# Mixer of an AdaLN transformer block: routing counts moved to the end of TensorE's step, row positions one step later, the scaled l3 first on GpSimd

## The diff under test

On VectorE the low half of zT and the residual with its statistics come first in the step, then the positions of the group five back (before: four back), then the first gating, the output residual, scale, shift and gate product of the group four back, the other gatings, and at the end the score sums, y times ga, and the marks. TensorE makes the counts at the end of its step. GpSimd begins its step with l3 times ga, raises the two roots to the power one after the other, each with its own semaphore, and scatters the group five back; the mixer has one step more. ScalarE normalises zm ahead of the second norm and behind its first gelu. Outside the mixer's steps, the first loads of the mixer are issued behind those of y and x2 for group 1, the load of the experts' weights goes from step 2 to step 7, and in the set-up VectorE makes 5 of the 16 pole diagonals, TensorE sums the filter in one go, and VectorE copies it out after set-up step 1 (before: 3).

```diff
@@ -304,7 +304,7 @@
 
         FIRST_MOD = (bank[2], bank[3])
         pole_sum = bank[4][:, 0:length]
-        POLES_FIRST = 12
+        POOL_FIRST, POOL_END = 5, 11
 
...
@@ -327,7 +327,7 @@
             with engine.Fori(first // 4, NG // 4) as h:
                 for i in range(4):
                     step(h * 4 + i, i, True)
-            for s in range(NG, NG + 4):
+            for s in range(NG, NG + 5):
                 step(s, s % 4)
...
@@ -456,33 +456,33 @@
             for i in range(STAGES):
                 sp.wait_ge(y_out[i], 16 * NCG // STAGES)
             sp.dma_start(y_now[0][:, :], y_dram.ap()[:, 0:GT]).then_inc(yx2_in[0], 16)
-            load_xin(0, 0)
-            load_ga(0, 0)
-            load_cs(0, 0)
-
             def step(s):
-                if s == 2:
+                if s == 7:
                     sp.dma_start(raw_sb[:, 2 * ff:], raw[:, 2 * ff:]).then_inc(S["ups_in"], 16)
                     sp.dma_start(down_raw[:, :], downs).then_inc(S["down_in"], 16)
                 if s + 1 < NG:
                     wait(sp, "yx_s", s)
                     for t, d in ((y_now, y_dram), (x2_now, x2_dram)):
                         sp.dma_start(t[(s + 1) % 2][:, :], d.ap()[:, ds((s + 1) * GT, GT)]).then_inc(yx2_in[(s + 1) % 2], 16)
+                if s == 0:
+                    load_xin(0, 0)
+                    load_ga(0, 0)
+                    load_cs(0, 0)
                 if 2 <= s <= NG:
                     wait(sp, "gay_s", s - 2)
                     wait(sp, "l3g_s", s - 2)
                     load_ga(s - 1, (s - 1) % 2)
                     wait(sp, "l3_mm", (s - 2) * SEQ)
                     load_xin(s - 1, (s - 1) % 2)
-                if 2 <= s < NG + 2:
-                    if s >= 2 + ROW_SETS:
-                        sp.wait_ge(sorted_out[s % 2], ALL * ((s - 2 - ROW_SETS) // 2 + 1))
-                    load_gb(s - 2, (s - 2) % ROW_SETS)
-                if 2 <= s <= NG:
-                    wait(sp, "h2_s", s - 2)
-                    load_cs(s - 1, (s - 1) % 2)
-
-            for s in range(NG + 2):
+                if 3 <= s < NG + 3:
+                    if s >= 3 + ROW_SETS:
+                        sp.wait_ge(sorted_out[(s - 3) % 2], ALL * ((s - 3 - ROW_SETS) // 2 + 1))
+                    load_gb(s - 3, (s - 3) % ROW_SETS)
+                if 4 <= s < NG + 3:
+                    wait(sp, "h2_s", s - 4)
+                    load_cs(s - 3, (s - 3) % 2)
+
+            for s in range(NG + 3):
                 step(s)
 
             for i in range(2):
...
@@ -620,9 +620,18 @@
 
                 if has(s, 2, loop):
                     gelu(0)
+                if has(s, 1, loop):
+                    wait(act, "trZ", s - 1)
+                    hold(act, "rms2_s", s)
+                    for j in range(TILES):
+                        i = act.activation(znorm[:, j * P:(j + 1) * P], tok(s - 1, j), ACT.Copy, scale=rms2[:, j:j + 1])
+                    i.then_inc(S["znorm_s"], 1)
                 if has(s, 2, loop):
                     gelu(1)
                     gelu(2)
+                if has(s, 1, loop):
+                    act.wait_ge(S["trZ"], s)
+                    act.activation(zT[0][:, :], bank[1][:, :], ACT.Copy).then_inc(S["zT_hi"], 1)
                 if has(s, 3, loop):
                     act.wait_ge(S["nmr_s"], s - 2)
                     wait(act, "h2_s", s - 3)
@@ -630,14 +639,6 @@
                         i = act.activation(cent[:, j * P:(j + 1) * P], row_part(rows[(q - 3) % 4], ROW, X1, X1 + P)[:, j, :], ACT.Identity,
                                            scale=rstd2[:, j:j + 1], bias=nmr[:, j:j + 1])
                     i.then_inc(S["xhat_s"], 1)
-                if has(s, 1, loop):
-                    wait(act, "trZ", s - 1)
-                    hold(act, "roots_s", s)
-                    for j in range(TILES):
-                        i = act.activation(znorm[:, j * P:(j + 1) * P], tok(s - 1, j), ACT.Copy, scale=rms2[:, j:j + 1])
-                    i.then_inc(S["znorm_s"], 1)
-                    act.wait_ge(S["trZ"], s)
-                    act.activation(zT[0][:, :], bank[1][:, :], ACT.Copy).then_inc(S["zT_hi"], 1)
                 if has(s, 0, loop):
                     hold(act, "y2_s", s + 1)
                     for j in range(TILES):
...
@@ -708,6 +709,8 @@
 
             dve.tensor_scalar(row(0), m[:, P:2 * P], 1.0, None, ALU.add)
             dve.tensor_copy(row(1), m[:, 0:P]).then_inc(S["mod01_ready"], 1)
+            for n in range(POOL_END, poles):
+                dve.tensor_scalar(pole_diag[n], ident, C("residues")[:, n:n + 1], None, ALU.mult).then_inc(S["diag_dve"], 1)
 
             def other_modulations():
 
@@ -832,9 +835,8 @@
                 if s == 0:
                     scale_win()
                 elif s == 1:
+                    filter_rows()
                     other_modulations()
-                elif s == 3:
-                    filter_rows()
 
             dve.wait_ge(S["mvar1"], 1)
             phase1(dve, step, setup_part)
...
@@ -871,60 +873,66 @@
                     dve.wait_ge(yx2_in[q % 2], loaded(s, q % 2, 32))
                     wait(dve, "outp", s)
                     dve.tensor_tensor(yx[:, :], y_now[q % 2][:, :], x2_now[q % 2][:, :], ALU.mult).then_inc(S["yx_s"], 1)
+                if has(s, 2, loop):
+                    dve.wait_ge(S["zT_hi"], s - 1)
+                    low_part(zT, bank[1], "zT_lo")
+                if has(s, 3, loop):
+                    if has(s, 7, loop):
+                        dve.wait_ge(sorted_out[1 - q % 2], loaded_all(s - 7, 1 - q % 2))
+                    dve.wait_ge(S["gay_s"], s - 2)
+                    x1_half(0)
+                    x1_half(1).then_inc(S["bn2"], 1)
+                    hold(dve, "bn2", s - 2)
+                    if has(s, 4, loop):
+                        hold(dve, "nmr_s", s - 3)
+                    for j in range(TILES):
+                        i = dve.bn_aggr(mv[:, 2 * j:2 * j + 2], stats[:, 6 * j:6 * j + 6])
+                    i.then_inc(S["mean_s"], 1)
+                    dve.wait_ge(S["mean_s"], s - 2)
+                    dve.tensor_tensor(negm[:, :], mv[:, :].rearrange("p (j k) -> p j k", k=2)[:, :, 0], minus[:, :], ALU.mult).then_inc(S["mvar2"], 1)
+                if has(s, 5, loop):
+                    other_q = 1 - q % 2
+                    dve.wait_ge(S["pre_s"], s - 4)
+                    dve.wait_ge(S["back_s"], s - 4)
+                    wait(dve, "base_s", s - 5)
+                    if has(s, 7, loop):
+                        dve.wait_ge(sorted_out[other_q], loaded_all(s - 7, other_q))
+                    dve.scalar_tensor_tensor(pos[other_q][:, :], bank[3][:, 0:TILES], base[other_q][:, :], back[:, :], ALU.add, ALU.add).then_inc(S["pos_s"], 1)
+                    dve.tensor_tensor(base[1 - other_q][:, :], bank[3][:, TILES:TILES + 1], base[other_q][:, :], ALU.add).then_inc(S["base_s"], 1)
+                if has(s, 2, loop):
+                    gated(0)
+                if has(s, 0, loop):
+                    dve.wait_ge(S["outp"], s + 1)
+                    dve.tensor_tensor(group(s), bank[2][:, :], group(s), ALU.add).then_inc(S["y2_s"], 1)
+                p3 = product[:, :].rearrange("p (j c) -> p j c", c=P)
                 if has(s, 4, loop):
                     h2 = row_part(rows[q], ROW, 0, P)
-                    p3 = product[:, :].rearrange("p (j c) -> p j c", c=P)
                     dve.wait_ge(S["xhat_s"], s - 3)
                     dve.wait_ge(cs_in[q % 2], loaded(s - 4, q % 2, 16))
                     dve.tensor_tensor(tiles(cent[:, :]), tiles(cent[:, :]), per_sequence(cs_rows[q % 2], 0, 2), ALU.mult).then_inc(S["h2a_s"], 1)
                     dve.wait_ge(S["h2a_s"], s - 3)
                     dve.tensor_tensor(h2.rearrange("p (b q) c -> p b q c", b=SEQ), tiles(cent[:, :]), per_sequence(cs_rows[q % 2], 1, 2), ALU.add).then_inc(S["h2_s"], 1)
                     dve.wait_ge(S["h2_s"], s - 3)
+                    wait(dve, "score_s", s - 4)
                     dve.tensor_tensor(p3, h2, gate_row[:, :].rearrange("p (o c) -> p o c", o=1).to_broadcast([P, TILES, P]), ALU.mult).then_inc(S["prod_s"], 1)
+                if has(s, 2, loop):
+                    gated(1)
+                    gated(2)
+                if has(s, 4, loop):
                     dve.wait_ge(S["prod_s"], s - 3)
                     dve.reduce_sum(score[:, :], p3, axis=mybir.AxisListType.X).then_inc(S["score_s"], 1)
-                if has(s, 3, loop):
-                    if has(s, 7, loop):
-                        dve.wait_ge(sorted_out[1 - q % 2], loaded_all(s - 7, 1 - q % 2))
-                    dve.wait_ge(S["gay_s"], s - 2)
-                    x1_half(0)
-                if has(s, 2, loop):
-                    dve.wait_ge(S["zT_hi"], s - 1)
-                    low_part(zT, bank[1], "zT_lo")
+                if has(s, 2, loop):
+                    dve.wait_ge(ga_in[q % 2], loaded(s - 2, q % 2, 16))
```

(113 more changed lines are left out.)

## The program it belongs to

```python
mod = silu(c) @ wmod                                   # sa, ca, ga, sb, cb, gb per sequence
h = layernorm(x) * (1 + ca) + sa
# attention part: a gated long convolution and a gated MLP
z = rmsnorm(h) @ in_proj_w.T ; z = short_conv(z) + short_b ; x2, x1, v = split(z)
xv = x1 * v
filt = sum_s residues * exp(log_poles * t)             # 16 poles per channel
y = (long_conv(xv, filt) + xv * D_skip) * x2
y = y @ out_proj_w.T + h
zm = rmsnorm(y)
mlp = gelu(zm @ l1_w.T) * (zm @ l2_w.T) @ l3_w.T
x = x + ga * (y + mlp)
# expert part: top-1 of two experts, and a shared one
h = layernorm(x) * (1 + cb) + sb
e = argmax(h @ gate_w.T)
x = x + gb * (relu(h @ w1[e] + b1[e]) @ w2[e] + b2[e] + relu(h @ sw1 + sb1) @ sw2 + sb2)
```

## Where the time went without the edit

| what | value |
|---|---|
| time, median of 3 runs | 637.42 us (635.0 to 638.98) |
| time of the profiled execution, and its span | 637.86 us, 636.0 us |
| TensorE (PE) busy | 534.3 us, 84% of the span |
| VectorE (DVE) busy | 438.6 us, 69% |
| ScalarE (ACT) busy | 374.5 us, 59% |
| GpSimd (POOL) busy | 296.6 us, 47% |
| chain of work that ended last | PE 52%, DVE 15%, POOL 12%, issue 9%, ACT 5%, DMA 4% |

### One profiled run, no edit

The page is one execution under the profiler, slowest core; times in us unless marked ns, Lnnn a source line. Parts: engine busy times, 40 slices in busy tenths (PEclk is TensorE's granted clock), DMA queues, the critical chain, the costliest instruction groups (busy, mean ns, idle before and its releaser), DMA issues.

```text
span 636.0 us, 11061 instructions
## 1 busy us (share of the span) xinstructions
PE 534.3 (84%) x2948; PEld 394.3 (62%) x2948; DVE 438.6 (69%) x1044; ACT 374.5 (59%) x898; POOL 296.6 (47%) x332
## 2 busy tenths in 40 slices
PE   6989999989288888778877774099999999999990
PEld 3544544547277676666665654078888888888870
DVE  3878888512248787888889886357776776777671
ACT  6567787742145454544554433078787787787770
POOL 7445455410025777766677666302234324324324
PEclk9999999989779797999999997589999999999996
DMA  7678677528765545566556542435545545546531
GB/s 198 190 244 280 210 221 230 205 87 270 241 229 119 145 143 166 151 203 179 149 162 159 157 101 87 137 110 175 172 161 188 183 151 188 190 140 199 174 116 33
DMA packets 92177, 108.80 MB, mean 171 GB/s; under 512 B 6273, under 2 KB 75281, under 8 KB 92145
## 3 DMA queue, kind: packets, MB, share of 16 engines
q1 hardware_dynamic: 81200, 84.52, 45.2%
q0 software_dynamic: 6272, 17.08, 7.5%
q10 hardware_dynamic: 4672, 6.82, 3.1%
HBM read 64.74 MB, written 25.76 MB: 142 GB/s over the span
## 4 chain that ended last, share of the span: by engine, by line
PE 52%; DVE 15%; POOL 12%; issue 9%; ACT 5%; DMA 4%; SPq 0%; POOLq 0%; DVEq 0%; ACTq 0%
PE bank L1204 17%; PE bank L1306 14%; PE bank L1138 10%; PE bank L1128 5%; POOL roots L1069 4%; PE bank L1193 4%; ACT cent L630 3%; DVE marks L897 2%; POOL sorted_rows L1077 2%; PE bank L1163 2%; DVE cent L879 2%; DVE rows L881 2%; DVE zT_lo L850 1%; DVE product L883 1%; DVE stats L867 1%
## 5 line engine op out<-in xcount | busy, mean ns | idle before, releaser
L1095 POOL DMA_INDIRECT out<-o_rows,dst x68 | 72.7, 1069 | 153.1 <-DVE dst L976 136.9
L953 DVE TENSOR_TENSOR hid_lo<-hid,hid_hi 128x512 fp32r<-128x512 f32 x136 | 92.9, 691 | 58.4 <-ACT hid_hi L667 34.7
L1138 PE MATMUL bank<-hT,win_taps 128*128 128x512 f32 (+2 forms) x192 | 87.3, 591 | 0.0
L1077 POOL DMA_INDIRECT sorted_rows<-rows,pos x64 | 72.3, 1130 | 23.6 <-issue 23.0
L619 ACT ACTIVATE mlp<-bank 112x512 f32<-112x512 f32 x48 | 28.7, 599 | 84.9 <-PE bank L1204 84.9
L1138 PEld LDWEIGHTS bank<-hT,win_taps 128*128 128x128 f32 x192 | 35.2, 190 | 38.2 <-issue 35.3
L1204 PE MATMUL bank<-zT_hi,w_hi 128*112 128x512 f32 x96 | 42.3, 440 | 19.6 <-issue 14.6
L1204 PE MATMUL bank<-h2T_hi,pick_up 128*128 128x512 f32 x136 | 56.2, 413 | 0.0
L1306 PE MATMUL bank<-hid_hi,pick_down 128*128 128x512 f32 x136 | 53.5, 396 | 0.6 <-DVE hid_lo L953 0.6
L1221 PE MATMUL bank<-l3g,mlp 112*128 112x128 f32 x384 | 50.1, 281 | 0.5 <-DVE mlp L857 0.5
L1221 PEld LDWEIGHTS bank<-l3g,mlp 112*128 112x128 f32 x384 | 45.8, 193 | 3.0 <-DVE mlp L857 1.4
(11 more groups left out here) (170 smaller groups left out, 1355.5 us busy)
## 6 DMA issues: line engine op xcount, KB each, us to landing
rows<-sorted_rows SPq DMA_DIRECT2D x17, 514.0 KB
pick_up<-w_both SPq DMA_DIRECT2D x17, 514.0 KB, 3.0
pick_down<-w_both SPq DMA_DIRECT2D x17, 514.0 KB, 3.1
toep_middle<-filter SPq DMA_DIRECT2D x8, 1024.0 KB, 7.3
toep_front<-filter SPq DMA_DIRECT2D x6, 1024.0 KB, 6.9
rows<-sorted_rows SPq DMA_DIRECT2D x17, 256.0 KB, 3.2
gate_rows<-stage ACTq DMA_DIRECT2D x16, 256.0 KB, 4.4
convolved<-stage SPq DMA_DIRECT2D x16, 256.0 KB, 4.2
```

The source lines that it names most:

```text
L953: dve.tensor_tensor(ring(hid_lo, k), ring(hid, k), ring(hid_hi, k).bitcast(F32), ALU.subtract).then_inc(S["hid_lo_s"], 1)
L1077: pool.indirect_dma_start(sorted_dram.ap(), bass.IndirectOffsetOnAxis(ap=pos[q % 2][:, j:j + 1], axis=0), rows[q][:, j * ROW:(j + 1) * ROW ...
L1095: pool.indirect_dma_start(out, bass.IndirectOffsetOnAxis(ap=dst[parity][:, j:j + 1], axis=0), o_rows[parity][:, j * P:(j + 1) * P], None). ...
L1138: i = pe.matmul(by_sequence(dst[:, :])[:, :, lag:], win_taps[:, at:at + P], by_sequence(h[:, :])[:, :, 0:length - lag], start=lag == 0, st ...
```

## On the chip

Run time went down by 4.1%.

The changed kernel takes 611.21 us (median of 4 runs, 610.38 to 611.23) against 638.2 us before on the same chip: ratio 0.9588, 95% interval 0.9567 to 0.9609, 27 us less. The profiled execution has a span of 609.4 us, before 636.0 us.

The account below looks back on a forecast made before the run. A program-order ring through VectorE's mark was taken to set the 13.3 us mixer step, with GpSimd next at 11.7 us. Sum: 637 - 22 (steps) + 5 (drain) - 2 (start) = 618; expected 619 us, between 606 and 633.

Parts of the forecast that it names:

- Slower or faster: Whole kernel: chances of 0.80 faster, 0.13 the same and 0.07 slower.
- a ring: Mixer step: program-order chain from marks through residual, statistics, root, normalising, scale and shift to marks sets 13.3 us; change cuts it.
- The next limit: Mixer step after the change: GpSimd limits at 11.7 us, so 1.6 us less per full step.
- the 10.8 and 11 us: Mixer step after the change: VectorE's busy time plus gaps about 10.8 us; TensorE, waiting for the last gating, near 11.
- the second root: GpSimd's mixer step: one more root, counted with its 9.4 us busy and scatter gaps to about 11.6 us.
- The longer drain: Mixer's end: last scatter a step later, one more set of four, about 5 us that nothing hides.
- The sum over the steps: Mixer's full steps: 1.6 us less in each of about 14, 22 us.
- The start: Before the mixer: earlier filter store and reordered first loads may give 1 to 3 us, 2 in the sum.
- the way to no gain: Mixer: l3 times ga or scatters stall VectorE 2 us again; step near 13.5 us, time about 645 us.

## Afterwards

### Why the prediction was right, and where it was short

**The main cause.** Before, VectorE's mark, 128x4 elements, took 1.7 us at the median of its 16 runs and 2.05 us in eight of them, because it lay under GpSimd's product of l3 and ga. Behind it came the second half of the residual, statistics, roots, normalising, scale and shift, and score, up to the next mark. The mark before:

```profile
L897 DVE SCALAR_TENSOR_TENSOR marks<-score,ones x16: 144/1678/2057, 202.7 to 396.2; 128x4 bf16<-128x4 f32 x16
```

The new order runs the mark at the other end of VectorE's step, while GpSimd issues scatters, in 0.15 us. With only that block taken out of the old order, by giving the mark an operand in PSUM and letting the two small operations behind it run later, the kernel fell from 638.1 to 613.9 us: 24 us of the change's 27. Most of the gain needs none of the later counts, positions or reordered gatings.

**Slower or faster: right.** The prediction said that VectorE's order holds the step of 13.3 us in a ring (a chain of work that leads from one mark to the next) with the mark itself held under GpSimd's product of l3 and ga, and that 1.6 us per step would go. In the last nine of the mixer's full steps it was 1.73 us (13.20 to 11.47). But the ring did not have to be cut for that: with the mark unblocked and the old order kept the step is 11.49 us. That both ways end within 0.02 us of each other does not follow from the prediction.

**The next limit: right.** The prediction said that GpSimd would take over at 11.7 us per step. It did at 11.47 us, with no free time in the step; with l3 times ga left out from the second group on, the step was 10.36 us and the kernel took 597.5 us (one run). So the 10.8 and 11 us that the prediction gave VectorE and TensorE were too high: they allow 10.36 us. And the second root, for which it added time on GpSimd, cost next to nothing: GpSimd is busy 28.14 us in three steps, before 28.17 us.

**The longer drain: right.** The prediction put the later last scatter at 5 us; the trace shows 4.2 us more between the last step and the last scatter. The later positions alone, in the old order, cost 5.4 us (643.5 us) and brought nothing back.

**The sum over the steps: mis-sized.** The prediction put it at 22 us, 14 full steps of 1.6 us. Measured are 29.0 us between the first and the last low half of zT, which VectorE makes once in each step: 15.5 us in the last nine steps and 13.5 us in the first six, 2.25 us each. The step that failed is to give the first steps the price of the loop. GpSimd, at which the loop stops, does not fill them: in the changed kernel it is busy 1.2 to 5.3 us in each of the first three, which have no scatters (the first is issued at 215.62 us, the fourth step begins at 208.49 us), and 8.0 to 9.4 us in the other three, against 9.5 us in a step of the loop. The six take 9.9 to 11.5 us each, where before they took 11.4 to 13.9 us.

The mark's block is only a part of that gain. With the mark unblocked and the old order kept these six steps took 71.0 us, before 77.4 us, with the whole change 63.9 us, and with VectorE's new order and the later positions alone 64.4 us. In the first two of them no group has a mark yet: they went from 23.2 to 19.9 us with the change, and stayed at 23.3 us with the mark unblocked. What set these two was not tested. The 7.1 us by which the change beats the unblocked mark here go into its drain, which is 6.6 us longer than with the mark unblocked (33.2 and 26.6 us from the last step to the last scatter). So of the whole change little is left beyond the mark's block: 2.7 us (613.9 to 611.2 us).

TensorE's clock has a small part, as far as one comparison shows. Before, the mean granted clock was 0.79 in the fourth and the sixth of these steps (a part of each ran at the lower of its two levels, 1.2 GHz), with the change 1.00 from the second step on. With only the positions and scatters later, the sixth step had 1.00 and was 0.35 us shorter (stretch, its length; PE, PEld, DVE, ACT, POOL busy; clock, DMA share, GB/s; first the kernel before):

```profile
242.38:256.28 13.90, 12.33 (x67) 10.04 (x67) 10.93 (x28) 6.26 (x21) 10.46 (x11) 0.79 0.56 165
242.67:256.22 13.55, 10.11 (x67) 8.35 (x67) 10.65 (x28) 6.39 (x21) 10.22 (x11) 1.00 0.60 165
```

**The start: not shown.** The prediction put the filter store and the first loads at 2 us. The mixer starts 1.3 us earlier in the changed kernel's trace (177.6 us, before 178.9 us), but four traces with the old set-up put this point at 178.9 to 181.0 us and two with the new at 177.6 and 178.8 us, and no run changed the set-up alone.

In the spans the terms add up to the 27 us: 29.0 over the steps, 1.3 at the start and 0.4 behind the scatters, less 4.2 in the drain, is 26.5 us.

**What the sum left out.** The prediction named a block of VectorE by l3 times ga in its new place as the way to no gain, and gave it no term in the sum. It came in part: the negated mean now loses 1.1 us there (1.25 us median, 0.16 us with l3 times ga left out):

```profile
L892 DVE TENSOR_TENSOR negm<-mv,minus x16: 161/1247/1878, 191.2 to 358.6; 128x4 f32<-128x4 f32 x16
```

With the new order on VectorE, but the root taken once over 8 columns on GpSimd and ScalarE as before, the negated mean was free, the step 10.96 us and the kernel 608.3 us. So the parts of the change beside VectorE's order and the later positions cost 3 us net (runs of 607.1 to 609.4 us against 610.4 to 611.2 us). In the loop, GpSimd's stretch from l3 times ga to the end of its roots is 3.4 us there and 3.9 us in the changed kernel, which is 0.5 us, as much as the steps differ by; the other parts were not separated.

**Why one operand matters.** SBUF and PSUM are the two memories that VectorE works on here. The mark took 1.73 us under l3 times ga with both operands in SBUF (with only the positions and scatters a step later) and 0.15 us under it with one in PSUM. In the Trainium skill, SBUF — State Buffer, Who interferes with whom, a VectorE instruction with two SBUF inputs contends with a GpSimd instruction that reads SBUF, and one of the two blocks fully. By that rule the mark and the negated mean (both 128x4, two SBUF inputs) are caught, and the residual, which reads PSUM and SBUF, is not; the traces agree, with 0.41 us for the residual under l3 times ga.

### What to carry to other kernels

When an operation of a few elements shows microseconds, look at what the other engine of VectorE and GpSimd runs in exactly that time, and move either one or feed it from PSUM before reordering a pipeline. Cost the steps of a pipeline's fill apart from its loop: an engine that limits the loop may be half idle there, as GpSimd is here (5.3 us busy in a step of 11.0 us). A lag of one more step is paid once in the drain, here 4 to 5 us over the kernel before, and has to be earned by the fill or the loop.

### What the hardware showed beside

A blocked VectorE operation is mostly not let in between two GpSimd instructions that follow one another, but it can be. l3 times ga is two instructions of about 1 us each. With only the positions and scatters a step later, the mark began 0.28 us after the first of them (336.79 against 336.51) and ended with the second (338.52 against 338.49), and the same in the eight other steps from 269.9 us on. But in two of the first steps of the kernel before, the mark ended about 1.0 us after the first had begun, with the second still to run (216.37 against 215.35, 243.41 against 242.39), and the operation behind it was held in its place, for 0.8 us:

```profile
242.39 1.95 POOL L1084 TENSOR_TENSOR l3g<-l_sb,ga_rows 112x384 f32<-112x384 f32 x2
242.97 0.44 DVE L897 SCALAR_TENSOR_TENSOR marks<-score,ones 128x4 bf16<-128x4 f32 x1
243.57 0.81 DVE L899 SCALAR_TENSOR_TENSOR back<-marks,from_end 128x4 f32<-128x4 bf16 x1 [0.16 <-DVE marks L897]
```

The block seems to work the other way too: on GpSimd the 128x4 multiply-add ahead of the second root takes 0.19 us at its shortest, but 0.59 us at the median in the changed kernel; in one step it runs from 327.66 to 328.25 us, beside VectorE's scale, with two operands in SBUF, from 327.52 to 328.19 us. And on GpSimd a power over two halves costs more than over the whole: 1.04 us for 128x4 and 1.67 us for 128x8.
